# Score sums and messages of a graph attention phase over four tiles at a time, TensorE's sums and VectorE's additions one step later

## The diff under test

In `att` alone (`U, MB = 2, 4`; `gat_att` keeps 1 and 2):

- `reduce` runs only in odd steps, over both `prod` buffers (four tiles, 1024 elements to 32 scores). `products` of an even step waits until that reduction is done, since it overwrites the first buffer.
- `message` runs only in even steps, for two pairs (four tiles, 1056 elements), into two of four `msg` buffers.
- `aggregate` takes pair p-15 and `add` takes pair p-16 (`AL` = 15), so the rescaling L970 falls in step 0 instead of step 7.

In both phases `onehot` waits for the sums of a slot's last use only (24 pairs back), and SyncE waits for the additions of an older group before it loads new masks over that group's slot.

```
+    U, MB = (1, 2) if gat else (2, 4)
+    AL = LAG if gat else LAG + 1
-        msg = m.sb("msg", [P, 2, 2, AW])
+        msg = m.sb("msg", [P, MB, 2, AW])
...
                     wait(sp, s_front, g * GP)
+                    wait(sp, s_add, (g - KR + 1) * GP)
                     masks(g, gs, gs % KR)
...
-                        pe.wait_ge(s_score, h * GP + GP)
+                        pe.wait_ge(s_score, (h * GP + GP) // U)
...
-                    pe.wait_ge(s_msg, T + 1)
+                    pe.wait_ge(s_msg, T // U + 1)
...
-                        t = pe.matmul(pag[p % 2][:, 0:AW], S[:, gs % RG, 2 * p + i, :], msg[:, p % 2, i, :],
+                        t = pe.matmul(pag[p % 2][:, 0:AW], S[:, gs % RG, 2 * p + i, :], msg[:, p % MB, i, :],
...
-                        ug, us, up, real = near(g, gs, p, -LAG)
+                        ug, us, up, real = near(g, gs, p, -AL)
...
-                    wait(act, s_agg, T - LAG - 5)
+                    wait(act, s_agg, T - RG * GP + 1)
...
-                    wait(act, s_msg, g * GP + p - VR * GP + 1)
+                    wait(act, s_msg, (g * GP + p - VR * GP) // U + 1)
...
-                        wait(v, s_score, T - 1)
+                        if p % U == 0:
+                            wait(v, s_score, T // U)
...
                 def reduce(g, gs, p):
                     v.wait_ge(s_front, g * GP + p + 1)
-                    v.tensor_reduce(score[:, gs % 2, :, 2 * p:2 * p + 2].rearrange("p h i -> p i h"),
-                                    prod[:, p % 2, :].rearrange("p (i h o) -> p i h o", i=2, h=H),
+                    t = slice(2 * (p + 1 - U), 2 * p + 2)
+                    v.tensor_reduce(score[:, gs % 2, :, t].rearrange("p h i -> p i h"),
+                                    prod[:, :, :].rearrange("p a (i h o) -> p (a i) h o", i=2, h=H),
                                     AX.X, ALU.add).then_inc(s_score, 1)
...
                 def message(g, gs, p):
-                    T = g * GP + p
+                    T, t = g * GP + p, slice(2 * p, 2 * p + 2 * U)
...
-                    wait(v, s_agg, T - 1)
-                    v.tensor_tensor(msg[:, p % 2, :, 0:H * VH].rearrange("p i (h o) -> p i h o", h=H),
-                                    vst[:, gs % VR, 2 * p:2 * p + 2, 0:H * VH].rearrange("p i (h o) -> p i h o", h=H),
-                                    alpha[:, gs % 2, :, 2 * p:2 * p + 2].rearrange("p h i -> p i h").unsqueeze(
-                                        3).to_broadcast([P, 2, H, VH]), ALU.mult).then_inc(s_msg, 1)
+                    wait(v, s_agg, T + U - MB)
+                    v.tensor_tensor(msg[:, p % MB:p % MB + U, :, 0:H * VH].rearrange("p a i (h o) -> p (a i) h o", h=H),
+                                    vst[:, gs % VR, t, 0:H * VH].rearrange("p i (h o) -> p i h o", h=H),
+                                    alpha[:, gs % 2, :, t].rearrange("p h i -> p i h").unsqueeze(
+                                        3).to_broadcast([P, 2 * U, H, VH]), ALU.mult).then_inc(s_msg, 1)
...
-                        vg, vs, vp, adds = near(g, gs, p, -LAG - 1)
+                        vg, vs, vp, adds = near(g, gs, p, -AL - 1)
...
-                        if sends:
+                        if sends and up % U == 0:
                             message(ug, us, up)
...
-                        if front and not gat:
+                        if front and not gat and p % U == U - 1:
                             reduce(g, gs, p)
```

## The computation

```
q = (x @ WQ).reshape(n, 8, 32); k = (x @ WK)...; v = (x @ WV)...
score = einsum('ehd,ehd->eh', q[dst], k[src]) / sqrt(32)
m     = segment_max(score, dst);  ex = exp(score - m[dst])
denom = segment_sum(ex, dst);     alpha = ex / denom[dst]
out   = segment_sum(alpha[..., None] * v[src], dst) ...
```

## Baseline

| | |
|---|---|
| runs | 9205.69 us median of 3 (9194.56 to 9231.67) |
| profiled execution | 9236.62 us, span of the core 9234.6 us |
| granted TensorE clock over the span | 0.808 |
| busy shares: TensorE, VectorE, ScalarE, GpSimd | 77%, 59%, 48%, 48% |

### One profiled run, no edit

One profiled execution on the slowest core, in us unless ns is written; L12 is line 12 of the kernel. 1 busy time (PEld: TensorE's weight loads), 2 busy tenths in 40 slices (PEclk: granted clock), 3 DMA queues, 4 the chain that ended last, 5 costly groups with the idle time before them and its releaser, 6 DMA issues. The chain is left out here.

```text
span 9234.6 us, 128447 instructions
## 1 busy us (share of the span) xinstructions
PE 7156.3 (77%) x33506; PEld 5265.9 (57%) x33506; DVE 5494.5 (59%) x14637; ACT 4399.7 (48%) x12878; POOL 4406.3 (48%) x4480
## 2 busy tenths in 40 slices
PE   8888888888888888445965777777777777767999
PEld 5555565565655556344854545544545545556887
DVE  6577777787777777763245444444444444483444
ACT  2466665666666664322533545455555554532222
POOL 2255555555555553064522555555555555532111
PEclk9888998889889888756987667677777676757999
DMA  7655555555555554454465333333333333346665
GB/s 202 160 158 152 156 159 152 152 159 161 155 153 159 151 156 133 143 160 142 136 200 174 82 82 83 82 84 83 83 84 83 82 83 82 83 136 205 209 212 159
DMA packets 785104, 1262.65 MB, mean 137 GB/s; under 512 B 284267, under 2 KB 525903, under 8 KB 784198
## 3 DMA queue, kind: packets, MB, share of 16 engines
q0 software_dynamic: 277536, 850.44, 33.1%
q1 hardware_dynamic: 506869, 403.99, 15.4%
HBM read 1058.91 MB, written 200.37 MB: 136 GB/s over the span
## 5 line engine op out<-in xcount | busy, mean ns | idle before, releaser
L667 POOL DMA_INDIRECT att_kv<-kv,att_idx x1872 | 1856.3, 992 | 1545.4 <-issue 1332.9
L667 POOL DMA_INDIRECT gat_att_vst<-ft,gat_att_idx x1872 | 1812.3, 968 | 1568.7 <-DVE gat_att_score L928 719.3
L745 PE MATMUL gat_att_pag<-gat_att_msg,gat_att_S 128*128 128x260 f32 x3744 | 1416.5, 516 | 24.5 <-issue 13.8
L703 PE MATMUL att_pqd<-sum_acc,att_ST 128*128 x3744 | 1115.2, 425 | 371.9 <-ACT att_ST L789 306.9
L745 PE MATMUL att_pag<-att_msg,att_S 128*128 128x264 f32 x3744 | 1166.5, 438 | 32.4 <-DVE att_msg L950 16.5
L703 PEld LDWEIGHTS att_pqd<-sum_acc,att_ST 128*128 128x128 f32 x3744 | 763.3, 210 | 557.7 <-issue 437.1
L789 ACT CAST gat_att_ST<-gat_att_pST 128x256 bf16<-128x256 f32 x936 | 348.4, 372 | 1470.5 <-DMA kv<-front_row 767.1
L745 PEld LDWEIGHTS gat_att_pag<-gat_att_msg,gat_att_S 128*128 128x128 f32 x3744 | 874.3, 259 | 301.8 <-issue 149.8
L789 ACT COPY att_ST<-att_pST 128x256 f32<-128x256 f32 x936 | 346.6, 370 | 1148.1 <-DMA front_xin<-in_x_dram 573.3
L745 PEld LDWEIGHTS att_pag<-att_msg,att_S 128*128 128x128 f32 x3744 | 702.7, 209 | 306.1 <-issue 121.5
L976 DVE TENSOR_TENSOR sums_acc<-sums_acc,gat_att_pag 128x260 f32 x936 | 395.4, 422 | 803.0 <-PE gat_att_pag L745 415.2
(11 more groups left out here) (478 smaller groups left out, 12036.7 us busy)
## 6 DMA issues: line engine op xcount, KB each, us to landing
sexp_w<-in_L_ffn_w_dram SPq DMA_DIRECT2D x112, 1024.0 KB
att_kv<-kv,att_idx POOLq DMA_INDIRECT x1872
gat_att_vst<-ft,gat_att_idx POOLq DMA_INDIRECT x1872
sexp_row<-stok SPq DMA_DIRECT2D x56, 516.0 KB
top_row<-tok SPq DMA_DIRECT2D x106, 258.0 KB
kv<-front_row SPq DMA_DIRECT2D x49, 520.0 KB
gat_yg<-ytok SPq DMA_DIRECT2D x14, 1792.0 KB
ft<-gat_row SPq DMA_DIRECT2D x14, 910.0 KB
```

Source lines behind the costliest of these rows:

```text
L667: pool.indirect_dma_start(row, None, rows_t, IndirectOffsetOnAxis(ap=idx[:, k, 2 * p + i:2 * p + i + 1], axis=0)).then_inc(s_g[p % R], 16)
L703: t = pe.matmul(pqd[p % 2][:, i * D:i * D + D], lhs, acc[:, bass.ds(b + 1, 1), 0:D], start=True, stop=True)
L745: t = pe.matmul(pag[p % 2][:, 0:AW], S[:, gs % RG, 2 * p + i, :], msg[:, p % 2, i, :], start=(i == 0), stop=(i == 1))
```

## Timing with the edit

Run time went down by 1.0%.

The changed kernel takes 9119.70 us (median of 5 runs, 9104.93 to 9164.42) against 9211.37 us of the kernel before on the same chip: ratio 0.9899, 95% interval 0.9883 to 0.9914, so 1.0% or about 92 us faster. The forecast was 72 us. The profiled execution took 9164.42 us.

What follows compares the result with a forecast made beforehand. VectorE was taken to set the pace in quiet steps, with TensorE close behind; the rest of a group was the chain and its stalls. -61 + 70 - 82 - 0 + 1 = -72 us gave 9134 us, range 9045 to 9245.

Steps and rivals of the forecast that it cites:

- the instructions: VectorE's double messages and double reductions, 468 of each, save their fixed parts once in two steps: 61 us less work.
- the product's wait: On VectorE, even-step products wait for the reduction directly in front: 0.20 us in 351 pairs, 70 us lost.
- Work moved under idle time. This decides.: VectorE work moved ahead of the chain's head and L883 disappears in idle time there: 82 us gained, bounds 0 and 102.
- the step's first part: Ahead of the chain's head VectorE gets 0.41 us more work a group, 0.38 of it hidden: 44 us.
- the odd-step addition: VectorE's addition comes 0.62 us sooner after the product, covered by TensorE's sum no longer being behind a message: no cost.
- the later sum beside the double message: TensorE's sum one step later, its message made earlier, so the gap before L745's weights goes: taken as 0, bound 58 us.
- The wait eats it: Rival: the product's wait costs 112 us against 61 saved, no work hidden: +51 us, 9257; chance 0.11.
- Nothing to be measured: Rival: TensorE's stalls pass on whatever VectorE does in them, so only -18 us, 9188; chance 0.24.
- TensorE's clock: Rival: TensorE's clock falls more often; a quarter more of 790 us costs up to 99, leaving +27, 9233; chance 0.07.
- TensorE's lead pays: Rival: TensorE's sum, freed from the message, shortens each group's stall, 58 to 164 us more gain, about 9024; chance 0.08.

Runs made afterwards that it cites:

- half_gather: The changed kernel with one of the two gathers of each pair left out in the first edge phase, zeros in its tile: 8691.06 us, 0.9418 of the kernel before.
- fac7: The changed kernel with the accumulator's rescaling back at the end of step 7 instead of in step 0: ratio 0.9881 to the kernel before.
- sum_only: The changed kernel with messages per pair again in four buffers; score sums stay doubled and the later sum and addition stay: ratio 0.9962 to the kernel before.
- merge_only: The changed kernel with TensorE's sum and VectorE's addition back in their old steps, messages and score sums over four tiles: ratio 0.9967 to the kernel before.
- add_last: The changed kernel with the double reduction issued ahead of the addition in odd steps: ratio 0.9951 to the kernel before.
- msg_first: The changed kernel with the double message issued ahead of the product in even steps: ratio 0.9959 to the kernel before.
- ahead3: The changed kernel with GpSimd's gathers at most three pairs ahead of the products instead of four: ratio 1.0013 to the kernel before.
- lag_buf4: The changed kernel with messages and score sums per pair again, four message buffers, only TensorE's sum and VectorE's addition one step later: ratio 1.0032 to the kernel before.
- before_half: The kernel before with one of the two gathers of each pair left out, zeros in its tile: 8600.44 us, ratio 0.9326 to the kernel before.

## Looking back

### Why the prediction was right, and where it was not

**The time.** 72 us forecast, 92 measured, inside the range and on the right side. Two of the sum's terms are what they were said to be: the instructions (1250 and 1210 ns forecast, 1253 and 1210 measured), and the product's wait (0.20 us in 351 pairs forecast, 70 us; 0.22 in 351 measured, 77 us). The count is right for another reason than the one given: step 2 does pay, 0.14 us of idle time a group in half_gather, and it is the product of step 4 that doesn't, since the chain's L915 lies between. Of a semaphore after each of several VectorE copies in a row the Trainium skill (VectorE: DVE Perf Modes, "The DRAIN you can't avoid") says that it costs nothing extra; for a product that waits for the reduction in front of it the trace disagrees, with 0.22 us from start to start.

**The step that failed: "Work moved under idle time. This decides."** It was worth -82 us, of which 44 ahead of the chain's head by the rescaling and the order of the work, 38 ahead of L883. It took idle time for a hole of fixed length into which work can be put. The runs say otherwise. With the rescaling taken out of the hole (fac7) the time stays, the idle time before the head stays at 46 us, and the work ahead of the head is no more than before. With the score sums alone doubled (sum_only) that work is even less, 0.60 + 0.62 + 0.45 + 0.40 + 0.60 = 2.67 us against 2.81, and the idle time fell to 67 us all the same. In the whole change VectorE's idle time rose by 56 us before L886 and by 47 before the product; before the head it fell by 122, before the addition by 33, before the message by 17. From the first to the last product VectorE's idle time is 730 us before and 673 after, so 57 less, and its busy time 2529 and 2495, so 35 less (61 us of fixed costs, less some 32 of lost overlap, 351 x 0.09, leave 29). That is the 92 of this phase: somewhat over a third of it shorter work, the rest a smaller sum of stalls, but not in the places or by the means of the step. Only with the gathers halved does the step's first part look as forecast: 0.41 us more work ahead of the head, and 50 us less idle time before it, where 44 were forecast.

**A second step that failed: the odd-step addition "covered by TensorE's sum being no longer behind a message".** It isn't covered in step 5, where TensorE is late (I put that down to the chain's last link ahead of its sum, which no run parts): 87 of the 115 us by which the addition's idle time grows in the halved kernels are behind TensorE's sum. I had costed it at nothing. The same holds for the later sum beside the double message: put at 0, it was worth 0.7 points (merge_only to the whole change), and by fac7 not through the place of the rescaling.

**What the gain is.** Take the halved gathers as each kernel's schedule almost without stalls of traffic. That is an assumption: it takes the two parts to add. Before, they add 3258.5 - 2626.2 = 632 us, with the change 3167.0 - 2706.5 = 461. So the change makes the quiet schedule 80 us longer and takes 172 off the stalls: 92 less. The forecast's nearest split is +9 for the schedule (-61 + 70) and -82 for what disappears in the stalls: errors of 71 and 90 us that nearly cancel. That the time came out right is partly luck.

**The rivals.** "The wait eats it" (+51) is what happens when the stalls are thinned: +80 to 91 us. "Nothing to be measured" was right in what it said of single waits: add_last and msg_first each remove one and pay for it at the product or the head. "TensorE's clock", which had the clock fall, is refuted: 0.88 became 0.90, and the time at 1.2 GHz, worked out as in the prediction, went from 790 to 642 us (0.10 x 2 x 3210; the rounding of the clock makes it 32 us either way). By the prediction's price those 148 us would be worth up to 74, so a better clock could in itself be much of the gain. Against that stands ahead3, at 0.93 and no faster than before; no run holds the clock fixed. "TensorE's lead pays" is refuted as a thing by itself (lag_buf4 +0.3%); beside the double message the lag is needed (merge_only).

**What stays open.** The stalls go with the number of gathers (and so of rows), or with GpSimd's instructions that issue them, which no run parts; hardly with the bytes. The zeros in the rows left out are a third difference that no run takes away alone. Why TensorE's results reach the others late then, no view shows. The late copies themselves fell by only 50 us with the change (565 to 515), so much of the 172 us is in what a late result sets off, which isn't shown either. Nor is it shown by which path four-tile instructions shorten these stalls. Messages and sums gain separately and by like amounts, but the idle time before the head fell only where the sums are doubled and the addition comes later (53.5, 46.3, 67.5 us), not with messages or the lag alone (196.5, 196.4), nor with both doubled and no lag (207). With the gathers halved the clock is higher, which could be cause as well as effect of the shorter stalls; and it is 0.94 in half_gather against 0.99 in before_half, so part of the 80 us, of the 87 behind TensorE's sum above all, may be the clock's.

### What to carry to other kernels

Idle time is not a hole that work can be put into until it is known what ends it: take that cause away, here by leaving out half of the gathers, in the kernel before and in the changed one, and see what the change is worth then. A product that needs the reduction directly ahead of it on VectorE costs some 0.2 us more here than its place in a full queue, and merging two instructions saved 0.06 or 0.07, so such a merge pays in steady state only if what follows doesn't depend on the merged one. And where another engine's stalls set the length, the parts of a change don't add: a lag that loses alone was worth 0.7 points beside the merging.

### What the runs showed of the hardware

Half of the indirect gathers taken away, with every compute instruction kept, shortens the phase of the kernel before by 632 us of 3259, and TensorE's granted clock is 0.99 instead of 0.88, with the same matmuls (half of the messages that they sum are zeros). The Trainium skill (TensorE: Matmul & The Clock Gate, Part 1) ties the clock to idleness, and the pair agrees: TensorE is busy 92% and 82% of the time. Half of the bytes at the same number of gathers does little of this: 0.45 points, and the clock stays at 0.90.

ScalarE's copy of a transposed tile starts up to 5.9 us after the recorded end of TensorE's matmuls and of ScalarE's own instruction before it, in the kernel before, and never more than 0.04 us after them with half the gathers. A VectorE product that waits for the reduction in front of it starts 0.13 us after its recorded end, and 0.09 us before it where it doesn't wait. GpSimd's issue of one gather became longer with the change, 992 to 1030 ns.
